# Old-key matmuls in pieces, another order of GpSimd's work, combination by groups, and chunks of 3, 3, 3, 3, 3 and 1 blocks

## The diff under test

The chunks become 3, 3, 3, 3, 3 and 1 blocks with other ticks for their tiles; the old-key matmuls come in eight pieces in ticks 4 to 11, with two copies of their result; GpSimd's fills and gathers come behind the second `rstd_of` of a step; blocks are combined group by group, with a store after each group; and the tables give one word for a tile (row and expert) in place of a row for each and packed experts for eight.

```diff
-CHUNKS = ((0, 4), (4, 4), (8, 3), (11, 2), (13, 2), (15, 1))
+CHUNKS = ((0, 3), (3, 3), (6, 3), (9, 3), (12, 3), (15, 1))
+OLD = 4
 TILE_TICKS = {
-    0: ((1, 16, 5), (2, 0, 9), (3, 0, 9), (4, 0, 8), (5, 0, 8)),
-    1: ((5, 17, 4), (6, 0, 12), (7, 0, 12), (8, 0, 11)),
-    2: ((8, 17, 4), (9, 0, 13), (10, 0, 14)),
-    3: ((10, 17, 4), (11, 0, 10), (12, 0, 9)),
-    4: ((12, 19, 2), (13, 0, 21)),
-    5: ((13, 21, 15),),
+    0: ((1, 2, 10), (2, 2, 10), (3, 2, 11)),
+    1: ((4, 2, 10), (5, 2, 10), (6, 2, 11)),
+    2: ((7, 2, 10), (8, 2, 10), (9, 2, 11)),
+    3: ((10, 2, 14), (11, 2, 14), (12, 2, 3)),
+    4: ((13, 0, 31),),
+    5: ((13, 31, 15),),
 }
-COMBINE = {6: (0, 1), 7: (2, 3), 9: (4, 5), 10: (6, 7), 11: (8, 9), 12: (10,), 13: (11, 12, 13, 14)}
+COMBINE = {5: (0, 1), 6: (2,), 8: (3, 4), 9: (5,), 11: (6, 7), 12: (8,), 13: (9, 10, 11, 12, 13, 14)}
@@ SyncE
             def store_result(blk):
-                sp.wait_ge(s_res, blk + 1)
                 for g in range(G):
+                    sp.wait_ge(s_cmb, 4 * G * blk + 4 * g + 4)
                     sp.dma_start(out[GB * g:GB * (g + 1), TB * blk:TB * (blk + 1), :],
...
-                row = sp.value_load(x_row[0:1, i:i + 1], min_val=0, max_val=NROWS - 128)
+                words[i] = sp.value_load(x_word[0:1, i:i + 1], min_val=0, max_val=8 * (NROWS // 128) - 1)
...
-                e = word[0] // 8 ** (k % 8) % 8
+                e = words.pop(i) % 8
...
-                    elif t == 26:
-                        store_result(comb[0])
-                    elif t == 34:
-                        store_result(comb[1])
+                    elif t in (18, 26, 34):
+                        store_result(comb[(t - 18) // 8])
...
-            for blk in COMBINE[FINAL + 1][2:] + REST:
+            for blk in COMBINE[FINAL + 1][3:] + REST:
                 store_result(blk)
@@ GpSimd
-                for k in range(2):
-                    for g in range(G):
+                for g in range(G):
+                    for k in range(2):
                         at = y_slots[:, k, G * blk + g:G * blk + g + 1]
...
-            def dispatch(blk):
-                scatter(blk)
-                if blk in LAST:
-                    fill(LAST[blk])
             for blk in range(NSLOT - 1):
                 rstd_of(2 * blk + 1)
+                rstd_of(2 * blk + 2)
                 if blk:
-                    dispatch(blk - 1)
-                rstd_of(2 * blk + 2)
-            for s in range(FINAL + 1):
+                    scatter(blk - 1)
+            for s in range(FINAL):
                 blk = s + NSLOT - 1
                 rstd_of(2 * blk + 1)
-                dispatch(blk - 1)
-                if len(COMBINE.get(s, ())) > 1:
-                    gather(COMBINE[s][1])
+                scatter(blk - 1)
                 rstd_of(2 * blk + 2)
-                if s < FINAL and COMBINE.get(s + 1):
-                    gather(COMBINE[s + 1][0])
-            dispatch(NBLK - 1)
+                if blk - 1 in LAST:
+                    fill(LAST[blk - 1])
+                for nxt in COMBINE.get(s + 1, ())[0:2]:
+                    gather(nxt)
+            rstd_of(2 * NBLK - 1)
+            scatter(NBLK - 2, (0,))
+            rstd_of(2 * NBLK)
+            scatter(NBLK - 2, (1,))
+            fill(NCH - 2)
+            scatter(NBLK - 1)
+            fill(NCH - 1)
@@ ScalarE
-                        if t == STEP0 + 2:
-                            old_rows(s)
+                        if t in (OLD + 5, OLD + 9):
+                            old_rows(s, (t - OLD) // 8)
@@ TensorE
-            def weigh_old(s):
-                wait_apart(pe, s_rows, s + 1)
-                for b, k in BY_QUADRANT_KEYS:
-                        g, b8 = b // GB, b % GB
+            def weigh_old(s, b8):
+                if b8 == 0:
+                    pe.wait_ge(s_rows, s + 1)
+                for k in range(2):
+                    for g in range(G):
                         quad = slice(Q32 * g, Q32 * (g + 1))
                         m = pe.matmul(ps_wide[quad, D * b8:D * (b8 + 1)], prob_T[quad, b8, k, :],
                                       ring_rows[quad, k, b8, :], start=(k == 0), stop=(k == 1))
-                m.then_inc(s_o_ps, 1)
+                if b8 % 4 == 3:
+                    m.then_inc(s_o_ps, 1)
...
                         if t == 1:
                             cross_scores(s)
-                            weigh_old(s)
+                        if OLD <= t < OLD + GB:
+                            weigh_old(s, t - OLD)
@@ VectorE
-            def combine(i, blk, b, half):
-                g = i % G
+            def combine(i, blk):
+                b, g, at = blk % 2, i // 4, i % 4
...
-                if i == 0:
-                    dve.wait_ge(s_yc[b], 128 * half + 128)
+                if at == 0:
+                    dve.wait_ge(s_yc[b][g], 32 * (blk // 2) + 32)
```

More of the change, by code:

```diff
@@ L208, in adaln_block_kernel @@
         experts = sb("experts", [128, NWORDS], U32)
-        x_row = sb("x_row", [128, NTILES], U32)
+        x_word = sb("x_word", [128, NTILES], U32)
         y_base = sb("y_base", [128, NCH, E])
@@ L356, in adaln_block_kernel @@
         s_give = [sem(f"s_give{q}") for q in range(RING)]
-        s_yc = [sem(f"s_yc{b}") for b in range(2)]
+        s_yc = [[sem(f"s_yc{b}_{g}") for g in range(G)] for b in range(2)]
         s_cmb = sem("s_cmb")
-        s_res = sem("s_res")
         s_out = [sem(f"s_out{b}") for b in range(2)]
@@ L426, in rows_stored @@
                 sp.sem_inc(s_rows, 1)
-            word = [None]
+            words = {}
             def load_tile(i):
@@ L440, in load_tile @@
                     sp.wait_ge(s_xTp, i - RING + 1)
-                row = sp.value_load(x_row[0:1, i:i + 1], min_val=0, max_val=NROWS - 128)
-                sp.dma_start(xg[:, q, :], xs_dram[bass.ds(row, 128), :]).then_inc(s_xg[q], 16)
+                words[i] = sp.value_load(x_word[0:1, i:i + 1], min_val=0, max_val=8 * (NROWS // 128) - 1)
+                sp.dma_start(xg[:, q, :], xs_dram.rearrange("(r p) d -> r p d", p=128)[
+                    bass.ds(words[i] // 8, 1), :, :].rearrange("a p d -> p (a d)")).then_inc(s_xg[q], 16)
             def load_weights(i):
[L445 to L449, removed]
+                q = i % WRING
                 if i >= WRING:
                     sp.wait_ge(s_h1, i - WRING + 1 + SEED2)
-                e = word[0] // 8 ** (k % 8) % 8
+                e = words.pop(i) % 8
                 sp.dma_start(w1_cur[:, q, :], W1[bass.ds(e, 1), :, :].rearrange("a d f -> d (a f)")
@@ L603, in rstd_of, with scatter @@
                 pool.tensor_tensor(nmr[:, :], nmean[:, :], rstd[:, :], ALU.mult).then_inc(s_rs, 1)
-            def scatter(blk):
+            def scatter(blk, ks=range(2)):
                 b = blk % 2
@@ L610, in scatter @@
                 pool.wait_ge(s_slot, blk + 1)
-                for k in range(2):
+                for k in ks:
                     for g in range(G):
@@ L631, in gather @@
                     pool.wait_ge(s_out[b], 16 * G * (blk // 2))
-                for k in range(2):
-                    for g in range(G):
+                for g in range(G):
+                    for k in range(2):
                         at = y_slots[:, k, G * blk + g:G * blk + g + 1]
-                        pool.indirect_dma_start(yc[:, b, k, g, :], None, y_dram[0:128 * TILE0[n_th + 1], :], bass.IndirectOffsetOnAxis(at, 0)
-                                                ).then_inc(s_yc[b], 16)
-            def dispatch(blk):
-                scatter(blk)
-                if blk in LAST:
-                    fill(LAST[blk])
+                        pool.indirect_dma_start(yc[:, b, k, g, :], None, y_dram[0:128 * TILE0[n_th + 1], :],
+                                                bass.IndirectOffsetOnAxis(at, 0)).then_inc(s_yc[b][g], 16)
             for blk in range(NSLOT - 1):
                 rstd_of(2 * blk + 1)
+                rstd_of(2 * blk + 2)
                 if blk:
-                    dispatch(blk - 1)
-                rstd_of(2 * blk + 2)
-            for s in range(FINAL + 1):
+                    scatter(blk - 1)
+            for s in range(FINAL):
                 blk = s + NSLOT - 1
                 rstd_of(2 * blk + 1)
-                dispatch(blk - 1)
-                if len(COMBINE.get(s, ())) > 1:
-                    gather(COMBINE[s][1])
+                scatter(blk - 1)
                 rstd_of(2 * blk + 2)
-                if s < FINAL and COMBINE.get(s + 1):
-                    gather(COMBINE[s + 1][0])
-            dispatch(NBLK - 1)
+                if blk - 1 in LAST:
[9 more added lines that the diff above has]
+            fill(NCH - 1)
             for blk in COMBINE[FINAL + 1] + REST:
@@ L727, in zero_exp, with old_rows @@
                 act.activation(z_zero, m_old, ACT.Exp, scale=-1.0, bias=w2b_col[:, 0:1]).then_inc(s_ez, 1)
-            def old_rows(s):
-                act.wait_ge(s_o_ps, s + 1 + SEED)
```

(53 more changed lines are left out.)

## The computation

```python
# h = layernorm(x) * (1 + ca) + sa;  x = x + ga * attn(h)
# h = layernorm(x) * (1 + cb) + sb;  x = x + gb * ffn(h)
def step(buf, q_i):                     # attn: a scan over 192 tokens, window of 64 rows
    ki = concatenate([buf, zeros((B, 1, D))], axis=1)
    alpha = softmax(einsum('bwd,d->bw', q_i[:, None, :] * ki, w2_w) + w2_b[0], axis=1)
    v_i = einsum('bwd,bw->bd', ki, alpha)
    return concatenate([buf[:, 1:, :], v_i[:, None, :]], axis=1), v_i
# attn = layernorm(tanh(v_local) * feature + feature)
# ffn: top 2 of 8 by router logits, softmax over the two gates
y_e = relu(x @ W1[e] + b1[e]) @ W2[e] + b2[e]      # 128 -> 512 -> 128
out = sum_e gate_e * y_e
```

## Where the time went without the edit

| | before |
|---|---|
| median of 3 runs | 1079.03 us (1073.54 to 1079.51) |
| profiled execution, its own time | 1083.22 us |
| its span | 1081.2 us |
| PE busy | 702.2 us (65%) |
| VectorE busy | 643.1 us (59%) |
| ScalarE busy | 442.0 us (41%) |
| GpSimd busy | 411.4 us (38%) |
| mean granted TensorE clock | 0.768 |
| chain that ended last | PE 39%, DVE 19%, POOL 14%, issue 9%, ACT 8% |

### One profiled run, no edit

The page is one execution under the profiler, slowest core; times in us unless marked ns, Lnnn a source line. Parts: engine busy times, 40 slices in busy tenths (PEclk is TensorE's granted clock), DMA queues, the critical chain, the costliest instruction groups (busy, mean ns, idle before and its releaser), DMA issues.

```text
span 1081.2 us, 26710 instructions
## 1 busy us (share of the span) xinstructions
PE 702.2 (65%) x8094; PEld 646.8 (60%) x8094; DVE 643.1 (59%) x3274; ACT 442.0 (41%) x1529; POOL 411.4 (38%) x575
## 2 busy tenths in 40 slices
PE   2236112360796868585896969788768786769980
PEld 2125111260795857575786858678758775769970
DVE  5493434887648586878477786848758367231112
ACT  0341211322353535353481826347254462537650
POOL 7590233424120303054514506362460562637044
PEclk8558555675797868686897979789688885869985
DMA  9930000012250414042352615355253461447652
GB/s 170 146 110 4 3 18 19 21 22 79 67 136 26 125 39 123 27 112 91 100 154 70 191 44 160 87 141 163 71 150 96 117 174 28 142 143 198 183 161 65
DMA packets 116381, 107.39 MB, mean 99 GB/s; under 512 B 15985, under 2 KB 88625, under 8 KB 116242
## 3 DMA queue, kind: packets, MB, share of 16 engines
q1 hardware_dynamic: 104242, 84.30, 31.0%
q0 software_dynamic: 9920, 20.34, 6.3%
q10 hardware_dynamic: 2080, 1.05, 0.3%
HBM read 75.22 MB, written 27.26 MB: 95 GB/s over the span
## 4 chain that ended last, share of the span: by engine, by line
PE 39%; DVE 19%; POOL 14%; issue 9%; ACT 8%; SPq 5%; DMA 4%; ACTq 1%; POOLq 0%; DVEq 0%
PE ps_h L976 10%; PE ps_y L994 10%; PE ps_wide L930 5%; POOL xs_dram L614 4%; PE ps_wide L944 4%; POOL yc L635 3%; ACT hid L760 3%; DVE prod L1435 3%; DMA ring_rows<-v_rows 2%; PE ps_y L995 2%; SPq L399 2%; POOL xs_dram L620 2%; PE ps_scan L911 2%; DVE col L1442 2%; POOL x_sb L586 2%
## 5 line engine op out<-in xcount | busy, mean ns | idle before, releaser
L976 PE MATMUL ps_h<-x_T,w_cur 128*128 128x128 f32 x1360 | 192.2, 287 | 20.5 <-ACT hid L760 14.0
L994 PE MATMUL ps_y<-w_sb,hid 128*128 x1360 | 190.5, 285 | 20.2 <-ACT y_out L768 19.7
L760 ACT ACTIVATE hid<-ps_h,b_sb 128x128 f32<-128x128 f32 x680 | 195.1, 379 | 10.4 <-issue 7.6
L976 PEld LDWEIGHTS ps_h<-x_T,w_cur 128*128 128x128 f32 x1360 | 173.9, 199 | 34.7 <-issue 31.1
L635 POOL DMA_INDIRECT yc<-y_dram,y_slots x128 | 126.4, 987 | 168.0 <-issue 93.4
L994 PEld LDWEIGHTS ps_y<-w_sb,hid 128*128 128x128 f32 x1360 | 171.4, 198 | 26.9 <-issue 26.4
L598 POOL TENSOR_TENSOR rstd<-mv,eps_t 128x4 f32<-128x4 f32 x32 | 6.5, 204 | 388.8 <-DVE mv L1164 326.9
L614 POOL DMA_INDIRECT xs_dram<-h_rows,slots x128 | 126.5, 988 | 62.5 <-issue 42.3
L747 ACT ACTIVATE wgt<-cross 128x1 f32<-128x1 f32 (+3 forms) x192 | 61.8, 322 | 120.6 <-DVE cross L1447 73.4
L1433 DVE SCALAR_TENSOR_TENSOR prod<-wgt,cross 128x1 f32<-128x1 f32 (+3 forms) x192 | 33.3, 173 | 105.2 <-ACT wgt L747 100.1
L768 ACT ACTIVATE y_out<-ps_y 128x128 f32<-128x128 f32 x170 | 47.6, 280 | 117.7 <-PE ps_y L995 115.6
(11 more groups left out here) (219 smaller groups left out, 1388.7 us busy)
## 6 DMA issues: line engine op xcount, KB each, us to landing
w_cur<-in_L_ffn_W_dram SPq DMA_DIRECT2D x170, 256.0 KB
xg<-xs_dram SPq DMA_DIRECT2D x170, 64.0 KB
y_dram<-y_out SPq DMA_DIRECT2D x170, 64.0 KB, 2.6
x_sb<-in_L_attn_feature_dram SPq DMA_DIRECT2D x32, 128.0 KB, 10.6
out_dram<-yc SPq DMA_DIRECT2D x64, 64.0 KB
ring_rows<-v_rows SPq DMA_DIRECT2D x48, 64.0 KB
w_sb<-in_L_ffn_W_dram SPq DMA_DIRECT2D x8, 256.0 KB, 4.4
xs_dram<-h_rows,slots POOLq DMA_INDIRECT x128
```

Of the source, the lines that this page charges most:

```text
L760: m = act.activation(hid[:, i % 2, f, :], ps_h[:, i % 2, 128 * f:128 * (f + 1)], ACT.Relu, bias=b1_sb[:, e, f:f + 1])
L976: m = pe.matmul(ps_h[:, i % 2, 128 * f:128 * (f + 1)], w1_cur[:, i % WRING, 128 * f:128 * (f + 1)], x_T[:, i % 2, :], start=True, stop=True)
L994: pe.matmul(ps_y[:, 0:128], hid[:, i % 2, f, :], w2_sb[:, e, f, :], start=(f == 0), stop=False)
```

## A guess before measuring

The kernel was taken as a chain of twelve serial VectorE, ScalarE and TensorE scan steps. Nine steps give back 57 us, two before them some 6, the tail costs 2: -61 from 1079 makes 1018 us, range 988 to 1052.

## Measured

The kernel now needs 4.6% less time.

The changed kernel takes 1026.9 us (median of 4 runs, 1026.25 to 1032.38) against 1078.71 us for the kernel before on the same chip (median of 4 runs): ratio 0.9541, 95% interval 0.9496 to 0.9585. The profiled execution spans 1024.3 us (before 1081.2).

A forecast was written before the change was run, and what follows sets the result against it.

The forecast's parts named there:

- the start: Two steps ahead of the nine scan steps: to give back some 6 us more.
- the tail: Behind the last step: +22 for tiles, -27 for PE no longer held, +10 for gathers, -3 for groups; +2 us in total.
- The steps' length: Nine scan steps between 340.87 and 901.43 us: 56 us each instead of 62.3, giving back 57 us.
- The store's wait goes: Old-key matmuls in eight pieces from tick 4: the 3.07 us wait for the ring-row store disappears, counted as 3 us gain.
- The long steps should fall: Chunk-closing and gathering steps: with fill and gather behind the reciprocal deviation, they fall to the short step's length, 55.6 us.
- the credit of 27 us: Behind the last step: PE no longer holds nine tiles of the last closed chunk against a blocked epilogue, -27 us.
- their price: Tiles behind the last step: 2.2 us each, from 473 PE instructions, 25 tiles, in 54.37 us at full clock.
- the ten more: Ten more expert tiles lying behind the last step, forecast to add 22 us.
- The end behind the last tile: Last two gathers come after the last tile instead of one, +10 us, less 3 for combination by groups.
- The strongest way to the other side: Pieces and idle ticks leave TensorE at lower clock; steps stay 62 us, kernel about 1090 us; chance of slower 0.07.

## Looking back

### Why the prediction was right in its number, and wrong in half of its reasons

The forecast was 1018 us in 988 to 1052, clearly faster; 1026.9 us was measured. The main cause of the gain is the new placement of the expert tiles (chunks, ticks, and the steps of the combination that go with them), which puts ten or eleven in one run of ticks for most steps, together with GpSimd's fills and gathers moved behind the second reciprocal deviation. Put into the old kernel, these two parts alone gave 1014.78 us against 1080.73 us (ratio 0.9375), more than the whole change. The old-key matmuls in pieces lose about 2% of the time: with the pieces alone taken back the kernel took 1009.72 us, ratio 0.9325 instead of 0.9541. That the sum came out well is in part luck: the start gave some 15 us more than forecast and the tail cost some 19 us more.

**The steps' length: right, but partly by luck.** Nine steps of the scan were to take 56 us each instead of 62.3 us. They took 55.96 us (320.27 to 823.89 us), and gave 56.9 us for the 57 forecast. Two errors cancelled: the pieces cost time instead of saving it, and the steps without them are shorter than the 55.6 us that the prediction built on. With the matmuls whole the same nine steps took 53.8 us each.

**"The store's wait goes": the wait went, the gain did not.** The prediction counted 3 us of gain for a step from cutting 128 matmuls into eight pieces. It took the 3.07 us wait for the store of the ring rows and the 6.28 us of matmuls on the chain for a stop. But PE has a hole there anyway, while VectorE builds the step's system: with pieces it sat idle for 4.22 to 4.99 us at that point in every step. The pieces moved 0.76 us into each of eight ticks in which PE sets the pace (2.88 us for a tick instead of 2.12), and left PE at the lower clock at their start: the granted clock was 0.50 to 0.56 over the next 4 us, where it was 1.00 behind the whole matmuls. With the matmuls whole the eleven steps took 592.4 us, with pieces 612.8: 1.9 us lost for each step where 3 were to be gained. The Trainium skill, "TensorE: Matmul & The Clock Gate", Part 1 on the clock gate, has the array at 1.2 GHz after idleness and at 2.4 GHz after sustained work; the two traces agree, 2.01 us and 1.01 us for the same eight matmuls.

**"The long steps should fall" by GpSimd's order: wrong cause for most of it.** The prediction had read a stretch of 21 us of fill and gather ahead of a deviation, in one step, and laid all long steps to it. The order alone, put into the old kernel, changed nothing that can be measured (ratio 0.9976), and steps of 65.8 to 78.5 us stayed. New tiles alone took the eleven steps from 680.6 to 621.1 us. The long steps of the kernel before, 67.2 to 72.6 us, were the five with 14 to 17 tiles between two tick-18 points; the other six had 0 to 12. In four of the five a chunk's start put four or five tiles into ticks 16 to 20. The count alone does not do it, as fourteen tiles in ticks 2 to 15 fit into a step of 54.6 us with the new tiles alone and 56.8 us in the changed kernel. The trace of before already spoke against the prediction: three of its four steps with fills were short (52.8, 54.7 and 56.3 us; the fourth, 71.0 us, also gathers and has fourteen tiles), and the long step from 273.6 us has no fill and no gather. Its busy time by stretch (window, length, busy time and number of the PE matmuls and of the weight loads of the tiles' first layer, eight for a tile, then granted clock, DMA share, GB/s), first that long step, then a short one with fills:

```profile
273.60:340.80 67.20, 15.28 (x112) 13.66 (x112) 0.86 0.33 90
451.40:506.10 54.70, 8.54 (x64) 7.83 (x64) 0.75 0.34 96
```

The order does count once the tiles are even: it then took another 25.2 us from the steps, since five of the six steps that fill or gather ahead of the second deviation took 58 to 60 us and the sixth 56.1, where the others took 53 to 55. In the old kernel this did not show: with the old steps for the combination, a gather behind the deviation waited 20.39 us for its buffer and held the next step's first deviation, and that step grew from 57.3 to 70.5 us. The Trainium skill, "PSUM — Partial Sum Buffer", section on engine and sequencer instructions, says that GpSimd's queue is strictly first in, first out; the trace agrees, as in the kernel before four short operations on 128x4 elements came only behind sixteen indirect transfers of 1.27 us each (785.28 to 805.76 us).

**The start: too small.** The two steps ahead of the nine were to give 6 us. They gave 10.9, and the time up to the first tick 18 fell by another 9.7 us, 20.6 us together. The prediction did not look at the stretch ahead of the first tick 18, where no tile stretches a tick, so that GpSimd's scatters, and with the new chunks a fill, lie bare on the chain when they stand ahead of the second deviation. With GpSimd's old order alone put back, the first tick 18 came at 232.6 us instead of 211.1.

**The tail: "+2", measured +20.6 us.** The step that failed is the credit of 27 us for PE no longer held by a blocked epilogue, for which the prediction gave no sum. The first matmuls of the tiles behind the last step began 48.9 us after the last tick 18 (872.80 against 823.89), where before they began 62.8 us after (964.25 against 901.43): 14 us, about half of the credit. The second deviation does come earlier, but four scatters and the chunk's eight fills now stand behind it, until 865.49 us, and the chunk's first loads wait for them. PE stands still for two loads, 7.4 us in all:

```profile
869.63 0.48 PE L968 MATMUL ps_x<-ident,xg 128*128 128x128 f32 x1 [4.97 <-DMA xg<-xs_dram]
872.53 0.48 PE L968 MATMUL ps_x<-ident,xg 128*128 128x128 f32 x1 [2.42 <-DMA xg<-xs_dram]
```

The tiles then took longer than their price: 46 of them 117.1 us, 2.54 us each, where 2.2 us was read from a stretch at full clock. They had done so before too, 36 in 90.6 us, so that the ten more cost 26.4 us and not 22. Around the start of the last chunk PE waits up to 3.1 us at a time, in part for loads of rows (943.12 and 945.88 us), in part for what the profile does not name (923.12 and 966.99 us). The end behind the last tile was sized well: 34.4 us instead of 26.3, for which +7 had been forecast. This is the trace of GpSimd's gathers at the end, with the idle time before the first of a group:

```profile
970.15 0.94 POOL L630 DMA_INDIRECT yc<-y_dram,y_slots  x1 [39.88 <-DMA y_dram<-y_out]
...
995.54 0.94 POOL L630 DMA_INDIRECT yc<-y_dram,y_slots  x1 [5.66 <-DMA out_dram<-yc]
...
1014.37 0.94 POOL L630 DMA_INDIRECT yc<-y_dram,y_slots  x1 [0.30 <-issue]
```

Thirty-two gathers for four blocks follow the last tile of the chunk of three blocks in one row, 45 us from first to last, and PE's last matmul at 989.85 us is well inside them. Whether other last chunks would shorten this was not tried.

**"The strongest way to the other side": a part of it came.** It had the pieces and idle ticks leave PE at its lower clock for all tiles, so that the steps stay at 62 us and the kernel takes 1090 us. The clock did fall, but for 4 us of a step, and the pieces cost 20 us in the eleven steps and not 70.

What stays open: with GpSimd's old order kept, the new kernel's eleven steps took 620.9 us with pieces and groups and 621.1 us without both, so the pieces' loss of 20 us is that of the even, unheld steps. There, the five plain steps were 1.4 to 3.6 us longer with pieces, five of the six filling and gathering ones 1.6 to 2.7 us shorter and the sixth 0.3 us longer; no run took this apart. Combination by groups and the one-word table were never run by themselves, and chunks, ticks and the steps of the combination were only changed together, so how the gain of the tiles divides among these three is not shown.

### What to carry to other kernels

Work that waits on the chain is not a loss where its engine would have a hole anyway: look at what the engine does next if the work is taken away, and move it only into ticks that another engine paces. A helper queue that works in order should have its short, awaited operations ahead of its long, unawaited ones, but count also what those long ones wait for themselves, since they now hold the next short one. Two parts that each remove a different stop of the same steps can give 2.3% and nothing measurable alone and 6.3% together.

### What the runs showed of the hardware

Holes of 4.22 to 4.99 us in PE's work were followed by about 4 us at a granted clock of 0.50 to 0.56, in all eleven steps with pieces and tiles; with the matmuls whole, a hole of 2.84 us followed by 128 small matmuls left the clock at 1.00 for the tiles behind them, with 0.74 on average over the small matmuls. Most indirect transfers on GpSimd take 0.94 to 1.03 us and the next one starts 1.25 to 1.34 us after it, whether it scatters, fills or gathers, so that a block's eight cost 10 us of the queue.

Two stretches of the tail of the changed kernel (window, length, busy time of each engine, granted clock, DMA share, GB/s) show the price of a tile. A tile is 19 PE matmuls, so the second stretch holds some 20 tiles in 56 us at a clock of 0.97, where the kernel before had 473 matmuls, 25 tiles, in 55 us at 1.00 (965 to 1020 us):

```profile
870.00:920.00 50.00, 47.37 (x394) 46.19 (x394) 11.37 (x42) 32.07 (x126) 29.24 (x31) 0.92 0.72 210
920.00:976.00 56.00, 46.26 (x378) 43.68 (x376) 5.59 (x19) 30.51 (x119) 12.18 (x13) 0.97 0.61 172
```
